# Twelve exponentials with row sums, one for each head, in place of one wide pass and one of sums, in an audio tower on one Trainium2 core

## Chip, core and metric

The kernel runs on one core of one Trainium2 chip. A core has five engines that run side by side, each through its own list of instructions: TensorE (PE in the profile, with PEld for its weight loads), VectorE (DVE), ScalarE (ACT), GpSimd (POOL) and SyncE (SP, which here only issues DMAs). They wait for one another by semaphores. The metric is the time of one execution on the device, in microseconds (us); lower is better.

## What is computed

The reference chooses 88 of 125 tokens in each of 32 batches, then does a layer of attention with integers and a layer of 16 experts, each behind a layer norm with a residual. The change lies in the attention's softmax, which is made with integers. `x` below are the scores of 12 heads, 88 rows by 88 columns for each batch:

```
def log_int_softmax(x, scale, bits=4):
    x_int = x / scale
    x_int = x_int - max(x_int, axis=-1)
    n = 30.0
    x0_int = floor(-0.6931 / scale)
    x_int = maximum(x_int, n * x0_int)
    q = floor(x_int / x0_int)
    r = x_int - x0_int * q
    z = r * (r + b_int) + c_int
    exp_int = maximum(floor(z * exp2(n - q)), 0.0)
    exp_sum = sum(exp_int, axis=-1)
    ratio = round(exp_sum / maximum(exp_int, 1.0))
    big = floor(log2(ratio)) ...          # to the nearest power of two
    return exp2(-clip(big, 0, 15))        # 0 where big >= 16
h = tokens(x)
h = h + attention(layernorm(h))
h = h + experts(layernorm(h))
```

`z * exp2(n - q)` is the exponential that the change is about, and `exp_sum` its sum over the 88 columns of a head.

## The kernel before

**Tiles.** The 2816 chosen tokens lie in 24 tiles of 128 rows (`NT`), three tiles for four batches; such a group of four batches is a quad, and there are 8 (`NQ`). The attention goes through the 24 tiles in `slot(st, n, q)`, once for each tile on each engine; `st % 3`, called `i` in the code, says which tile of its quad it is, and much of the side work hangs on it. In front of this stage the tokens are scored, ranked and gathered; behind it come steps of 256 rows through the experts and a last sum.

**A tile's softmax.** All tensors of it are 128 rows by 12 heads by 88 columns (1056 columns), and there is one copy of each. ScalarE writes the scores as 8-bit integers, `S_u` (L934). VectorE takes the maximum of each head, `negmx` (L1422), and the difference, `S_w` (L1427). ScalarE makes the quotient `S_g` (L1011), VectorE the remainder `S_rho` (L1461) and the power of two `S_pow` (L1464), ScalarE the square `S_sq` (L1039, 32-bit). Then VectorE makes the exponentials: `S_e = (S_sq + K_KK) * S_pow` (L1497, `K_KK` is a column of `kf` with one number for each partition, `S_pow` is read as 16-bit floats, `S_e` is 32-bit), and `esum`, the sums over each head (L1501). ScalarE makes `1 / S_e` in two steps, a reciprocal root (L1051) and a square (L1057), both written to `S_sq`. In the next slot VectorE multiplies it with the sums, `S_ratio` (L1446), and makes from it `S_rb` and `S_p` (L1451, L1455); a DMA issued by SyncE turns `S_p` into `pTs` (`turn_p`, L547), and TensorE multiplies that with the values (L1856).

**Order on VectorE** in a slot: `negmx`, `S_w`, `pr` (L1435); one half of the next quad's values (L1282) in third tiles, or `low_tail` (L342 and L343) in second tiles; `S_ratio`, `S_rb`, `S_p` of the tile before; `S_rho`, `S_pow`; side work of the norms and the routing; `S_e` and `esum`; and in second tiles `top_experts` (from L1350), which waits for the gate products of TensorE (L1780).

**Order on ScalarE** in a slot: `S_g`, in second tiles parts of the next quad's queries and keys (`quant_qk`, L926), the next tile's `S_u`, the outputs `o8` and `oq` (L1021, L1025), scaling or splitting of expert weights (L903 to L912), `S_sq`; then the reciprocal root as soon as `e_ready` says that `S_e` is there, in first and second tiles another `quant_qk` that waits for TensorE, and the second square, which raises `y_ready`.

**GpSimd** in first tiles splits expert weights into high and low halves (`low_pair`, L664: four operations in a row, two on `w1s` and two on `w2s`, the second of each over 64 partitions); in second tiles it casts queries and keys (L758), in third tiles values (L773), and in between it issues the rows' indirect DMAs (L765).

**SyncE** issues in a fixed order, among others, the turning of a quad's rows for the gate products (L523, after `low_tail`) ahead of `turn_p` in second tiles.

Of the kernel before, what the change touches and what calls it, by code (L numbers as in the profile page):

```python
# [6 lines left out]
ALU = mybir.AluOpType  # L7
ACT = mybir.ActivationFunctionType
AX = mybir.AxisListType.X
F32 = mybir.dt.float32  # L10
F16 = mybir.dt.float16
BF16 = mybir.dt.bfloat16
# [8 lines left out]
H, DH = 12, 16  # L21
# [41 lines left out]
def audio_tower(nc, x, tok_w, tok_b, w_qkv, b_qkv, w_proj, b_proj, sw_qkv, sw_proj, s_a1, s_attn,  # L63
                s_a2, s_a3, ffn_scale, gate_w, gate_b, w1, b1, w2, b2, out):
    ctx = ExitStack()
    with ctx:
        def sb(name, shape, dt):
            return ctx.enter_context(nc.sbuf_tensor(name, shape, dt))
# [4 lines left out]
        def sem(name):  # L73
            return ctx.enter_context(nc.semaphore(name))
# [58 lines left out]
        S_pow = sb("S_pow", [128, H, KEEP], I16)  # L133
        S_sq = sb("S_sq", [128, H, KEEP], F32)
        S_e = sb("S_e", [128, H, KEEP], F32)
# [4 lines left out]
        esum = sb("esum", [128, H], F32)  # L140
# [163 lines left out]
        def y_ps(n):  # L304
# [7 lines left out]
            scored score_ready diag_ready bcast tied ranked picked gathered evac_x stat_a stat_b var1 root1   # L312
            norm1 high1 low1 pool_steps x_turned xr_filled xr_drained qk_cast bias_rows v_cast
            scores_ready u_ready max_ready w_ready g_ready rho_ready pow_ready sq_ready e_ready
            sum_ready inv_root y_ready ratio_ready rb_ready p_ready p_turned o_ready
            o8_ready oq_ready proj_ready pr_a resid stats2
            dve_chain root2 var2 base_ready shift2 norm2 high2 low2 tT_drained turned ter_copied coeffs
            spread root_ready
# [5 lines left out]
        s = {n: sem(n) for n in names}  # L324
# [9 lines left out]
        K_UQ, K_X, K_IX, K_GB, K_C, K_NB2, K_KK, K_CO, K_TINY = range(9)  # L334

        def k(col):
            return kf[:, col:col + 1]
# [9 lines left out]
        def quad_at(st, phase):  # L347

            q = (st - phase) // 3
            return q if (st - phase) % 3 == 0 and 0 <= q < NQ else None  # L350
# [28 lines left out]
        def fill(*name):  # L379

            return FILLS[name]
# [755 lines left out]
        def _(dve):  # L1137
# [109 lines left out]
            for g in range(NQ):  # L1247
# [7 lines left out]
                for j in range(4):  # L1255
# [4 lines left out]
                                             accum_out=rank[:, b:b + 1]).then_inc(s["ranked"], 1)  # L1260
# [17 lines left out]
            def quant_v(q, h, at, bank=v_ps):  # L1278
                dve.wait_ge(s["xr_filled"], at + 1)
                if q:  # L1280
                    dve.wait_ge(s["v_cast"], 4 * q + (2 * h - 2))
                dve.tensor_tensor(v8[0:MAIN, 2 * h:2 * h + 2, :], bank, vA[0:MAIN, :].unsqueeze(1).broadcast_to([MAIN, 2, C]),  # L1282
                                  ALU.mult).then_inc(s["xr_drained"], 1)
# [46 lines left out]
            def low_tail(q):  # L1330

                dve.wait_ge(s["high2"], q + 1)
                low_halves(dve, rows[q % 3], tn, s["low2"])
# [82 lines left out]
            def slot(st, n, q):  # L1416
                i, nxt = st % 3, st // 3 + 1 < NQ
                m = n - 3
                if st < NT:
                    dve.wait_ge(s["u_ready"], n + 1)  # L1420
                    dve.wait_ge(s["w_ready"], n)
                    dve.tensor_reduce(negmx[:, :], S_u[:, :, :], AX, ALU.max, negate=True).then_inc(s["max_ready"], 1)  # L1422
                    dve.wait_ge(s["max_ready"], n + 1)
                    dve.wait_ge(s["rho_ready"], n)
                    dve.wait_ge(s["g_ready"], n)

                    dve.scalar_tensor_tensor(S_w[:, :, :], S_u[:, :, :], k(K_C),  # L1427
                                             negmx[:, :].unsqueeze(2).broadcast_to([128, H, KEEP]), ALU.add,
                                             ALU.add).then_inc(s["w_ready"], 1)
                if 3 <= st < NT + 3:  # L1430

                    dve.wait_ge(s["proj_ready"], n - 2)
                    if st >= 4:
                        dve.wait_ge(s["resid"], n - 3)
                    dve.tensor_tensor(pr8[:, :], proj_ps, pA[:, :], ALU.mult).then_inc(s["pr_a"], 1)  # L1435
                if nxt and i == 2:
                    quant_v(q + 1, 0, fill(st, "v", 0))
                if quad_at(st, TURN) is not None and quad_at(st, TURN) < TAILQ:
                    low_tail(quad_at(st, TURN))
                if 1 <= st <= NT:  # L1440

                    dve.wait_ge(s["y_ready"], n)
                    dve.wait_ge(s["sum_ready"], n)
                    if st >= 2:
                        dve.wait_ge(s["rb_ready"], n - 1)
                    dve.scalar_tensor_tensor(S_ratio[:, :, :], esum[:, :].unsqueeze(2).broadcast_to([128, H, KEEP]), 2.0 ** -MOST,  # L1446
                                             S_sq[:, :, :], ALU.max, ALU.mult).then_inc(s["ratio_ready"], 1)
                    dve.wait_ge(s["ratio_ready"], n)
                    if st >= 2:
                        dve.wait_ge(s["p_ready"], n - 1)  # L1450
                    dve.tensor_scalar(S_rb[:, :, :], S_ratio[:, :, :], RATIO_M, None, ALU.mult).then_inc(s["rb_ready"], 1)  # L1451
                    dve.wait_ge(s["rb_ready"], n)
                    if st >= 2:
                        dve.wait_ge(s["p_turned"], 16 * (n - 1))
                    dve.tensor_scalar(S_p[:, :, 0:KEEP], S_rb[:, :, :].bitcast(I16), -1, 0x7F80, ALU.bitwise_xor,  # L1455
                                      ALU.bitwise_and).then_inc(s["p_ready"], 1)
                if st < NT:

                    dve.wait_ge(s["g_ready"], n + 1)
                    dve.wait_ge(s["sq_ready"], n)  # L1460
                    dve.scalar_tensor_tensor(S_rho[:, :, :], S_g[:, :, :], k(K_X), S_w[:, :, :], ALU.mult,  # L1461
                                             ALU.subtract).then_inc(s["rho_ready"], 1)
                    dve.wait_ge(s["e_ready"], n)
                    dve.tensor_scalar(S_pow[:, :, :], S_g[:, :, :], 127.0 - MOST, 128.0, ALU.add, ALU.mult).then_inc(s["pow_ready"], 1)  # L1464
                if nxt and i == 2:
                    quant_v(q + 1, 1, fill(st, "v", 1))
                if quad_at(st, NORM) is not None:
                    norm_rows(quad_at(st, NORM))
                if 3 <= st < NT + 3:
                    dve.wait_ge(s["pr_a"], n - 2)  # L1470
                    dve.scalar_tensor_tensor(xsel[:, m, :], pr8[:, :], sc[:, 4:5], xsel[:, m, :], ALU.mult,
                                             ALU.add).then_inc(s["resid"], 1)
                if i == 1 and st // 3 + 2 < NQ:
                    norm_x(q + 2)
                if 3 <= st < NT + 3:
                    dve.wait_ge(s["resid"], n - 2)
                    dve.bn_stats(stb[:, m, :], xsel[:, m, :]).then_inc(s["stats2"], 1)
                if quad_at(st, COEFFS) is not None:
                    row_coeffs(quad_at(st, COEFFS))
                if quad_at(st, RANK) is not None:  # L1480
                    find_slots(quad_at(st, RANK))
                if quad_at(st, NORM) is not None and quad_at(st, NORM) >= TAILQ:
                    low_tail(quad_at(st, NORM))
                if st == 1:
                    dve.wait_ge(s["bias_steps"], 4)
                    dve.tensor_tensor(bias_hl[:, 1, :], bias_in[:, :], bias_hl[:, 0, :], ALU.subtract).then_inc(s["bias_steps"], 1)
                    proj_constants()
                    lower_parts(pB, p_rows)
                if st == 2:
                    route_constants()  # L1490
                if st < NT:

                    dve.wait_ge(s["sq_ready"], n + 1)
                    dve.wait_ge(s["pow_ready"], n + 1)
                    dve.wait_ge(s["inv_root"], n)
                    dve.wait_ge(s["sum_ready"], n)
                    dve.scalar_tensor_tensor(S_e[:, :, :], S_sq[:, :, :], k(K_KK), S_pow[:, :, :].bitcast(BF16), ALU.add,  # L1497
                                             ALU.mult).then_inc(s["e_ready"], 1)
                    dve.wait_ge(s["e_ready"], n + 1)
                    dve.wait_ge(s["ratio_ready"], n)  # L1500
                    dve.tensor_reduce(esum[:, :], S_e[:, :, :], AX, ALU.add).then_inc(s["sum_ready"], 1)  # L1501
                if quad_at(st, GATE) is not None:
                    top_experts(quad_at(st, GATE))
                if st == NT:
                    step_blocks(0)
                if st == NT + 1:
                    step_table(0)
# [136 lines left out]
            for q in range(NQ):  # L1644
                for m in range(TOPK):
                    for i in range(2):
                        n = 3 * q + i
# [341 lines left out]
```

## Time and profile before

| | |
|---|---|
| time, median of 3 runs | 658.82 us (656.61 to 659.18) |
| the profiled execution | 656.87 us |
| its span, first to last instruction | 655.1 us |
| busy in the span: DVE | 535.2 us (82%), 1380 instructions |
| busy in the span: ACT | 443.7 us (68%), 782 instructions |
| busy in the span: POOL | 402.9 us (62%), 450 instructions |
| busy in the span: PE | 369.4 us (56%), 3593 instructions |
| `S_e`, L1497, 24 times | 38.2 us busy, 1591 ns each in the mean |
| `esum`, L1501, 24 times | 30.1 us busy, 1253 ns each in the mean |

The span is one execution on the chip taken by the hardware profiler; the time of that execution is a little longer, since it holds what lies around the span. Busy shares are means over stages with different limits. A row of the timeline gives the start and the length of an instruction, both in us; on VectorE an instruction can be shown to start before the one ahead of it has ended, so the distance between two starts is what one of them costs, not its length. In brackets stands how long the engine was idle before, and who ended that. `DVE_READ_ACCUMULATOR` is the second instruction of an operation with `accum_out`. POOL stands for GpSimd, and its lengths hold the time in which it was held up.

### The profile page before, as it was taken

How to read it: one execution, taken by the hardware profiler on the slowest of the kernel's cores; microseconds unless marked ns; L12 is line 12 of the kernel's file. 1: busy time of each engine (PE TensorE's matmuls, PEld its weight loads, DVE VectorE, ACT ScalarE, POOL GpSimd, SP SyncE). 2: the span in 40 equal slices, each digit the busy share in tenths (PEclk: the TensorE clock that was granted, in tenths of full speed). 3: DMA queues.
4: the chain of work that ended last, by engine and by line, in shares of the span. 5: the costliest groups of instructions: out<-in, count | busy, mean ns of one | idle time of the engine just before them, and what ended most of it. 6: DMA issues, size and time to landing. Idle time of an engine off the chain costs nothing.

```text
span 655.1 us, 13415 instructions
## 1 busy us (share of the span) xinstructions
PE 369.4 (56%) x3593; PEld 236.0 (36%) x3593; DVE 535.2 (82%) x1380; ACT 443.7 (68%) x782; POOL 402.9 (62%) x450
## 2 busy tenths in 40 slices
PE   0598254072452633534536221278979999999264
PEld 0144112031130311312313111256757777777153
DVE  3688699679898897798998989669769998988566
ACT  0046657478767677677686765376878899998753
POOL 9773433431546487586785885477777777777600
PEclk9999555555555555555555555578989999999679
DMA  8546997786959969743422432466467776682098
GB/s 196 67 64 179 366 279 154 257 250 209 304 124 335 226 205 324 154 102 85 114 53 61 101 73 64 107 147 135 116 142 141 124 136 137 137 143 60 14 390 306
DMA packets 191976, 107.76 MB, mean 164 GB/s; under 512 B 137746, under 2 KB 186011, under 8 KB 191906
## 3 DMA queue, kind: packets, MB, share of 16 engines
q1 hardware_dynamic: 181634, 89.22, 56.2%
q0 software_dynamic: 10272, 17.70, 8.8%
q8 instruction: 33, 0.54, 0.4%
q14 instruction: 37, 0.30, 0.2%
HBM read 23.61 MB, written 60.67 MB: 129 GB/s over the span
## 4 chain that ended last, share of the span: by engine, by line
PE 27%; DVE 23%; SPq 13%; issue 13%; DMA 12%; ACT 8%; POOL 2%; DVEq 0%; POOLq 0%; ACTq 0%
PE pS L1925 8%; DMA pTs<-S_p 5%; PE pP L1925 5%; SPq L523 5%; PE pX L1943 4%; DVE S_e L1497 3%; DVE negmx L1422 3%; PE pO L1943 3%; SPq L611 2%; DMA w2s<-expert_rows 2%; SPq L514 2%; PE pS L1666 2%; DMA arena<-in_x_dram 2%; PE pS L1668 2%; DMA bias_rows_hl<-bias_hl 2%
## 5 line engine op out<-in xcount | busy, mean ns | idle before, releaser
L836 POOL DMA_INDIRECT expert_rows<-stage,dest x118 | 124.0, 1051 | 37.3 <-issue 29.6
L765 POOL DMA_INDIRECT region<-rows,slots x60 | 73.7, 1228 | 23.5 <-issue 16.3
L758 POOL CAST arena<-arena 128x384 bf16<-128x384 int8 x42 | 27.0, 643 | 70.0 <-ACT arena L926 69.3
L1843 PE MATMUL pP<-WpT,oq 128*128 128x192 bf16 x72 | 15.9, 359 | 74.0 <-ACT oq L1025 69.2
L1710 PE MATMUL pX<-arena,WA 128*128 128x384 f16 x86 | 34.9, 509 | 39.1 <-ACT arena L926 28.2
L765 POOL DMA_INDIRECT region<-arena,slots x36 | 45.5, 1265 | 18.4 <-issue 11.2
L926 ACT ACTIVATE arena<-pX,qkB,qkA 128x384 int8<-128x384 f32 x43 | 28.4, 661 | 41.6 <-PE pX L1710 41.6
L664 POOL TENSOR_TENSOR w1s<-stage,w1s 128x768 f16<-128x768 f32 (+1 forms) x16 | 33.8, 2113 | 32.9 <-ACT w2s L912 32.3
L1856 PE MATMUL pO<-pTs,vq 88*32 88x96 bf16 (+1 forms) x576 | 12.5, 238 | 71.5 <-DMA pTs<-S_p 71.3
L1497 DVE SCALAR_TENSOR_TENSOR S_e<-S_sq,kf,S_pow 128x1056 f32<-128x1056 f32 x24 | 38.2, 1591 | 16.7 <-ACT S_sq L1039 16.6
L1011 ACT ACTIVATE S_g<-S_w,kf 128x1056 int16<-128x1056 uint16 x24 | 30.3, 1264 | 27.7 <-DVE S_w L1427 27.7
L1051 ACT ACTIVATE S_sq<-S_e,kf 128x1056 f32<-128x1056 f32 x24 | 28.1, 1171 | 26.0 <-DVE S_e L1497 25.7
L1628 DVE TENSOR_SCALAR arena<-pS 128x512 f32<-128x512 f32 x59 | 40.4, 685 | 4.8 <-PE pS L1925 3.6
L1446 DVE SCALAR_TENSOR_TENSOR S_ratio<-esum,S_sq 128x1056 uint16<-128x1056 f32 x24 | 30.9, 1287 | 9.8 <-ACT S_sq L1057 9.8
L1856 PEld LDWEIGHTS pO<-pTs,vq 88*32 88x32 bf16 x576 | 8.6, 118 | 80.7 <-DMA pTs<-S_p 80.4
L1737 PE MATMUL pS<-arena 32*96 32x88 bf16 (+1 forms) x576 | 33.3, 280 | 5.7 <-ACT S_u L934 4.7
L1843 PEld LDWEIGHTS pP<-WpT,oq 128*128 128x128 bf16 x72 | 7.8, 130 | 78.5 <-ACT oq L1025 71.5
L1943 PE MATMUL pX<-w2s,stage 128*128 x264 | 32.6, 250 | 3.8 <-ACT stage L1086 3.0
L1925 PE MATMUL pS<-arena,w1s 128*128 128x256 f16 x224 | 34.0, 283 | 0.0
L1422 DVE TENSOR_REDUCE negmx<-S_u 128x12 f32<-128x1056 int8 x24 | 29.8, 1243 | 4.7 <-ACT S_u L934 4.7
L1461 DVE SCALAR_TENSOR_TENSOR S_rho<-S_g,kf,S_w 128x1056 int16<-128x1056 int16 x24 | 32.6, 1358 | 1.3 <-ACT S_g L1011 1.3
L1427 DVE SCALAR_TENSOR_TENSOR S_w<-S_u,kf,negmx 128x1056 uint16<-128x1056 int8 x24 | 32.4, 1349 | 0.8
(428 smaller groups left out, 1434.6 us busy)
## 6 DMA issues: line engine op xcount, KB each, us to landing
region<-zrow SPq DMA_DIRECT2D x11, 3200.0 KB, 12.2
w1s<-expert_rows SPq DMA_DIRECT2D x16, 384.0 KB, 8.0
stage<-in_L_ffn_w_dram SPq DMA_DIRECT2D x16, 192.0 KB
stage<-in_L_ffn_w_dram SPq DMA_DIRECT2D x32, 96.0 KB
w2s<-expert_rows SPq DMA_DIRECT2D x8, 384.0 KB, 11.7
arena<-in_x_dram SPq DMA_DIRECT2D x4, 672.0 KB
expert_rows<-stage,dest POOLq DMA_INDIRECT x118
out_dram<-xsel SPq DMA_DIRECT2D x8, 198.0 KB
```

The costliest lines, as they stand in the source:

```text
L523: sp.dma_start(xTr[:, :, 128 * i:128 * i + 128], rows[q % 3][:, i, 0:2 * C], transpose=True).then_inc(s["turned"], 16)
L664: pool.tensor_tensor(ws[rows, kind + 1, two, :], st[rows, :, at:at + width], ws[rows, kind, two, :], ALU.subtract).then_inc(s["stage_low"], 1)
L765: pool.indirect_dma_start(region_rows, bass.IndirectOffsetOnAxis(ap=slots[q % 3][:, i, m:m + 1], axis=0), rows[q % 3][:, i, :].bitcast(I16 ...
L836: pool.indirect_dma_start(y_dram, bass.IndirectOffsetOnAxis(ap=dest[(st - 7) % 8][:, j:j + 1], axis=0), ysb[b][:, j, :], None, bounds_chec ...
L1422: dve.tensor_reduce(negmx[:, :], S_u[:, :, :], AX, ALU.max, negate=True).then_inc(s["max_ready"], 1)
L1461: dve.scalar_tensor_tensor(S_rho[:, :, :], S_g[:, :, :], k(K_X), S_w[:, :, :], ALU.mult, ALU.subtract).then_inc(s["rho_ready"], 1)
L1497: dve.scalar_tensor_tensor(S_e[:, :, :], S_sq[:, :, :], k(K_KK), S_pow[:, :, :].bitcast(BF16), ALU.add, ALU.mult).then_inc(s["e_ready"], 1)
L1628: dve.tensor_scalar(lin[r], hidLC[r], -6.0 * XS * WS, 8.0 * XS * WS, ALU.max, ALU.min).then_inc(s["l_done"], 1)
L1710: ins = pe.matmul(bank[:, 0:384], W[:, 128 * c:128 * c + 128], xT[:, kind, :], start=n == 0, stop=n == 2)
L1737: ins = pe.matmul(pS[rows, j, KEEP * c:KEEP * c + width], qT[r][blk, c, at:at + m], keys, start=True, stop=True)
L1925: ins = pe.matmul(dst, w1s[:, kind, bass.ds(k_, 1), 128 * window:128 * window + 128].rearrange("p o f -> p (o f)"), rhs, start=n == 0, sto ...
L1943: ins = pe.matmul(y_ps(st - 5)[:, j, :], lhs, w2s[:, kind, bass.ds(k_, 1), :].rearrange("p o f -> p (o f)"), start=n == 0, stop=n == 4)
```

## The change

`S_e` is no longer made in one operation over 12 heads and 1056 columns but in twelve, one for each head, of 88 columns. Each has an `accum_out`, in which VectorE leaves the sum of what it wrote, so that `esum` comes out column by column with no pass of its own. The semaphore `sum_ready` is gone, and what waited for it waits for `e_ready`, which is now raised by the last of the twelve, behind its sum. The wait for `ratio_ready`, which keeps `esum` from being overwritten while the tile before still needs it, stands ahead of the first piece.

```
                     dve.wait_ge(s["y_ready"], n)
-                    dve.wait_ge(s["sum_ready"], n)
+                    dve.wait_ge(s["e_ready"], n)
...
                     dve.wait_ge(s["inv_root"], n)
-                    dve.wait_ge(s["sum_ready"], n)
-                    dve.scalar_tensor_tensor(S_e[:, :, :], S_sq[:, :, :], k(K_KK), S_pow[:, :, :].bitcast(BF16), ALU.add,
-                                             ALU.mult).then_inc(s["e_ready"], 1)
-                    dve.wait_ge(s["e_ready"], n + 1)
                     dve.wait_ge(s["ratio_ready"], n)
-                    dve.tensor_reduce(esum[:, :], S_e[:, :, :], AX, ALU.add).then_inc(s["sum_ready"], 1)
+                    for h in range(H):
+                        ins = dve.scalar_tensor_tensor(S_e[:, h, :], S_sq[:, h, :], k(K_KK), S_pow[:, h, :].bitcast(BF16),
+                                                       ALU.add, ALU.mult, accum_out=esum[:, h:h + 1])
+                    ins.then_inc(s["e_ready"], 1)
```

## Rows read from the trace of the kernel before

**Rows 1.** Busy time by stage: start to end, length, engines, clock, DMA share, GB/s.

```profile
70.00:405.00 335.00, 134.80 (x1663) 70.57 (x1663) 288.02 (x506) 235.46 (x292) 196.71 (x181) 0.50 0.67 182
```

**Rows 2.** Chain that ended last, 153 to 379 us: start, us, what.

```profile
153.08 1.33 DVE S_e L1497
...
293.24 2.19 DVE S_e L1497
...
299.49 0.72 DVE arena L342
...
300.70 1.18 SPq L523
...
376.68 1.75 DVE S_e L1497
```

**Rows 3.** Waits of VectorE, 70 to 405 us: total, times, longest.

```profile
DVE arena L1350 <- PE pX L1780: 8.6, 6, 2.0
```

**Rows 4.** Timeline of VectorE in tile 5: start, us, instruction, tiles, idle before.

```profile
153.08 1.32 DVE L1497 SCALAR_TENSOR_TENSOR S_e<-S_sq,kf,S_pow 128x1056 f32<-128x1056 f32 x1 [0.65 <-ACT S_sq L1039]
...
155.60 1.24 DVE L1422 TENSOR_REDUCE negmx<-S_u 128x12 f32<-128x1056 int8 x1
```

**Rows 5.** Timeline of VectorE, two small operations with accumulators, 416 us.

```profile
416.35 0.23 DVE L1533 SCALAR_TENSOR_TENSOR ejunk<-ends,pcol,ones_e 128x16 f32<-128x16 f32 x1
...
416.66 0.08 DVE L1534 DVE_READ_ACCUMULATOR ejunk<-ends,pcol,nbf 128x1 f32 x1
```

**Rows 6.** Timeline of VectorE, the first and fourth rank of a group, 44 us.

```profile
43.49 0.34 DVE L1258 SCALAR_TENSOR_TENSOR S_e<-pO,early,S_sq 125x125 f32<-125x125 f32 x1
...
44.29 0.34 DVE L1258 SCALAR_TENSOR_TENSOR S_e<-pO,early,S_sq 125x125 f32<-125x125 f32 x1
```

**Rows 7.** Timeline of VectorE, two dot products of the scores, 9 us.

```profile
8.61 0.35 DVE L1152 CUSTOM_DVE_ANT_0 S_sq<-arena,early 125x192 f32<-125x192 f32 x1
...
8.89 0.35 DVE L1152 CUSTOM_DVE_ANT_0 S_sq<-arena,early 125x192 f32<-125x192 f32 x1
```

**Rows 8.** Timeline of GpSimd and VectorE in tile 12, a first tile.

```profile
247.55 1.66 POOL L664 TENSOR_TENSOR w1s<-stage,w1s 128x768 f16<-128x768 f32 x1
248.14 2.19 DVE L1497 SCALAR_TENSOR_TENSOR S_e<-S_sq,kf,S_pow 128x1056 f32<-128x1056 f32 x1 [1.07 <-ACT S_sq L1039]
...
249.28 2.54 POOL L664 TENSOR_TENSOR w1s<-stage,w1s 64x768 f16<-64x768 f32 x1
```

**Rows 9.** Groups of GpSimd by line and shape: busy us, mean ns, idle before.

```profile
L664 POOL TENSOR_TENSOR w2s<-stage,w2s 128x384 f16<-128x384 f32 x8 | 7.4, 922 | 0.6
```

**Rows 10.** Line 342, VectorE's: shortest, median and longest ns.

```profile
L342 DVE TENSOR_TENSOR rows<-tn,rows x5: 358/799/801, 211.2 to 428.6; 128x192 f16<-128x192 f32 x5
```

**Rows 11.** Timeline of VectorE and GpSimd in tile 13, and two later instructions.

```profile
259.49 0.44 DVE L1455 TENSOR_SCALAR S_p<-S_rb 128x1056 int16<-128x1056 int16 x1
259.57 0.71 POOL L758 CAST arena<-arena 128x384 bf16<-128x384 int8 x1 [2.19 <-ACT arena L926]
259.83 1.56 DVE L1461 SCALAR_TENSOR_TENSOR S_rho<-S_g,kf,S_w 128x1056 int16<-128x1056 int16 x1
...
264.10 0.50 POOL L758 CAST arena<-arena 128x384 bf16<-128x384 int8 x1
...
276.24 1.30 DVE L1461 SCALAR_TENSOR_TENSOR S_rho<-S_g,kf,S_w 128x1056 int16<-128x1056 int16 x1
```

**Rows 12.** Timeline of ScalarE at the start of tile 16, a second tile.

```profile
299.25 1.27 ACT L1011 ACTIVATE S_g<-S_w,kf 128x1056 int16<-128x1056 uint16 x1 [1.09 <-DVE S_w L1427]
```

**Rows 13.** Timeline at the end of tile 23: root on ScalarE, ratio on VectorE.

```profile
404.06 1.18 ACT L1051 ACTIVATE S_sq<-S_e,kf 128x1056 f32<-128x1056 f32 x1 [2.46 <-DVE S_e L1497]
...
406.39 1.26 DVE L1446 SCALAR_TENSOR_TENSOR S_ratio<-esum,S_sq 128x1056 uint16<-128x1056 f32 x1 [0.81 <-ACT S_sq L1057]
```

**Rows 14.** Timeline of ScalarE at the end of tile 0: root and second square.

```profile
83.54 1.18 ACT L1051 ACTIVATE S_sq<-S_e,kf 128x1056 f32<-128x1056 f32 x1 [1.19 <-DVE S_e L1497]
...
86.45 1.07 ACT L1057 ACTIVATE S_sq<-S_sq 128x1056 f32<-128x1056 f32 x1
```

More of the change, by code:

```diff
@@ L314, in audio_tower @@
             scores_ready u_ready max_ready w_ready g_ready rho_ready pow_ready sq_ready e_ready
-            sum_ready inv_root y_ready ratio_ready rb_ready p_ready p_turned o_ready
+            inv_root y_ready ratio_ready rb_ready p_ready p_turned o_ready
             o8_ready oq_ready proj_ready pr_a resid stats2
```

## The prediction

> **What bounds the kernel now.** I read the busy time by stage first, then the chain of waits, then the waits of VectorE. In the stage of the 24 attention tiles, from 70 to 405 us, VectorE is busy 288 of 335 us, ScalarE 235, GpSimd 197 and TensorE 135 [rows 1]: VectorE is the fullest engine, and this is the only stage that the diff touches. Full is not yet bound, so the chain has to say which of its instructions count. From about 142 us on it repeats every three tiles (a quad). Call them first, second and third tile by `st % 3` = 0, 1, 2. From a first tile's `S_e` (L1497) it runs through `esum` and, in the next slot, `negmx`, `S_w`, `pr` and `low_tail` (L342, L343) to the DMA queue that turns the rows (L523) [rows 2] and, behind it, `pTs`; a third tile's `S_e` is on it too, and the `negmx` behind it. A second tile's is not: there VectorE waits for the gate products of L1780 instead, six times, up to 2.0 us [rows 3]. The chain names `S_e` in tiles 5 to 21 twelve times, six first and six third tiles; the first and the last are shown [rows 2]. Tile 23's end is taken up below. Before 142 us it runs in the DMA queue.
>
> **Removed.** One `S_e` of 1056 columns and one sum. Where nothing disturbs them, the next instruction, `negmx`, starts 2.52 us after `S_e` did [rows 4].
>
> **Added.** Twelve pieces of 88 columns, each of which is two instructions here, the operation and a read of the accumulator. What counts is the distance from one start to the next. The nearest row has the same operation, a scalar read from a column and an accumulator, all in SBUF, with 16 columns: two of them in 0.31 us, 0.155 each [rows 5]. The same with 125 columns, one input in PSUM: three in 0.80 us, 0.267 each [rows 6]. The two differ by 1.03 ns per column, so 88 columns take 0.155 + 72 x 0.00103 = 0.229 us, of which some 0.14 is no streaming. Twelve take 2.75 us: 0.23 us more than the pair. The bounds: the dot products of the scores, another operation that also leaves a sum but has no scalar column, run at 0.28 us for 192 columns [rows 7], so 0.28 - 104 x 0.00103 = 0.173 for 88, 2.07 for twelve, 0.45 less than the pair. If the 0.08 us of the accumulator read [rows 5] were not hidden, 0.31 each, 3.7 us, 1.2 more than the pair. I take 0.229, since rows 5 and 6 have the operation itself and agree.
>
> **What POOL does with the gaps.** This is the larger term. `S_e` reads two tensors from SBUF, and in first tiles it meets GpSimd's weight splitting (L664, four operations in a row). At 247.55 us GpSimd's first runs 1.66 us; `S_e` starts at 248.14 and lasts 2.19 instead of 1.32 [rows 4, 8], so it waited 0.87, which fits its having started to stream only when GpSimd was done at 249.21. GpSimd's second, issued at 249.28, ends at 251.82, that is 1.49 us after `S_e` ended, though it is shown as 2.54 [rows 8]: each held the other off for a whole instruction. Its third takes 0.92 alone [rows 9], its fourth, over half the partitions, by the ratio of the first two 0.92 x 1.49 / 1.66 = 0.83. After `S_e` GpSimd has a wide opening, since `esum` and `negmx` read one tensor each and do not stop it.
>
> Does GpSimd get in between two pieces that follow one another with no wait? The trace has such a place [rows 11]: `S_p` starts at 259.49, GpSimd's cast is issued at 259.57 and is held up (0.71 us, a later one 0.50), and `S_rho`, which follows `S_p` at 259.83, takes 1.56 instead of the 1.30 of a later tile: the cast slipped in between the two, and VectorE paid for it. A piece leaves 0.14 us open behind every 0.09 of streaming. So I expect that piece 1 waits for GpSimd's first operation as `S_e` did, and that each of the other three takes the next opening: stalls of 0.87, 1.49 - 0.14 = 1.35, 0.92 - 0.14 = 0.78 and 0.83 - 0.14 = 0.69, in all 3.69 us. Before, the same path paid 0.87 in `S_e` and 0.44 in L342, which met GpSimd's last operation (0.80 against 0.36 [rows 10]); GpSimd will then be done by that time, and L342 gets its 0.44 back. A first tile thus becomes longer by 3.69 - 1.31 + 0.23 = 2.61 us.
>
> **What is late next.** `e_ready` is now raised behind the last accumulator read, 2.75 + 0.08 = 2.83 us after the first piece's start, and no longer 1.35: ScalarE's reciprocal root starts 1.5 us later without any stall. In the middle tiles this is hidden: its `S_g` waited 1.09 us for `S_w` behind a first tile's square [rows 12], against 1.5 - 0.2 = 1.3 now, but `S_g` is then late by 0.2 us and on no chain, which goes through `low_tail`. In tile 23 nothing covers it: `S_ratio` there waits for ScalarE already, 0.81 us, at the end of `S_e`, root, square [rows 13]: the full 1.5. In tile 0, GpSimd's last operation (0.69) and the 1.5 make 2.2; the root ended at 84.72, and the square at 86.45 stood behind a quantization of 0.67 that waited for TensorE [rows 14], so 86.45 - 0.67 - 84.72 = 1.06 is cover, and 1.1 us reach `S_p` and the DMA queue behind it. The waits dropped on VectorE's own semaphores cost nothing of note: 0.1 us a tile is within the 2.52.
>
> **The sum.** Six first tiles x 2.61 = 15.7; six third tiles x 0.23 = 1.4; tile 23 1.5; tile 0 1.1: 19.7 us. The profiled execution took 656.87 us for a span of 655.1, so 676.6. It lies 1.95 below the median shown; between the two bases I give 677.5 us.
>
> **The rivals.** (a) *GpSimd does not get in.* If VectorE, with the next piece always queued, keeps what the two share, a first tile costs 0.23 like a third: 12 x 0.23 + 1.5 + 0.4 (tile 0: 1.5 - 1.06) = 4.7, 661.6 us. For it: a piece's gap is short, and rows 11 show one opening only. Against it: that one opening is of the same kind. (b) *GpSimd gets in, but pieces cost 0.173.* Stalls 3.9, a first tile 2.15 longer, a third 0.45 shorter: 12.9 - 2.7 + 0.8 + 0.5 = 11.5, 668.4 us. (c) *Faster: pieces at 0.173 and no openings.* The one thing that decides is the distance between starts: under 2.52 / 12 = 0.21 us a tile is shorter. 12 x -0.45 + 0.8 in tile 23 = -4.6, 652.3 us. For it speaks rows 7; against it rows 5 and 6, which read a scalar column as the pieces do. (d) *Nothing seen:* a wait for the turning DMA takes the place of the stalls in first tiles too. Against it: that DMA is issued behind `low_tail` on this very chain [rows 2]; about 657 to 660.
>
> On (c) the Trainium skill has a rule, in "VectorE: DVE Perf Modes", section "The TRN2 errata": an operation between SBUF tiles costs 58 cycles and one per element at 0.96 GHz. By it twelve pieces would take an estimated 1.83 us and the wide pair 2.32, a saving of about 0.5 us a tile, some 650 us in all. The trace does not agree with the 58 cycles for this operation: rows 5 give 0.155 us for 16 columns where the rule has 0.077. The same section says that many small tiles pay the fixed part each time, which is what rows 5 and 6 show.
>
> **How the numbers follow.** Forecast 0.62, (a) 0.17, (b) 0.08, (c) 0.08, (d) 0.05. A measurement of this kernel can tell about 0.5%, 3.3 us, from no change. The forecast, (b) and the upper half of (a), which lies right at that bound, are slower: 0.80; the rest of (a) and (d) are the same: 0.12; (c) is faster: 0.08. The range reaches down to (a), 661, and up to 688: a first tile that loses another 1.2 us (accumulator reads not hidden) in all six would add 7, and third tiles that let GpSimd's casts in some more.
>
> **What would show it.** Right: the distance between pieces 0.22 to 0.24 us where nothing disturbs; in first tiles one or two pieces between GpSimd's four operations, and single pieces that last 1 us and more; L664's second operation at 1.5 to 1.6 instead of 2.54, L342 at 0.36 in all tiles; `S_ratio` of tile 23 idle some 2.3 us. Wrong: pieces in one unbroken row in first tiles with GpSimd's second operation longer than 2.5 us (then a), or a distance of 0.17 (then b or c). What would overturn the sum is a chain that leaves VectorE in first tiles.

## The result, and the profile after

The kernel with twelve pieces takes 677.04 us (median, 674.98 to 677.65), the one before 659.0 us beside it: a ratio of 1.028 (95% interval 1.0254 to 1.0305), 18.0 us more. The forecast was 677.5. The profiled execution took 674.98 us for a span of 673.2, so 18.1 us more than the one that the sum was made against.

The page of after has these totals and, among its groups, that of the pieces. `S_e` is L1498 now, and lines behind it are one less than before.

```profile
span 673.2 us, 13919 instructions
PE 367.9 (55%) x3593; PEld 234.2 (35%) x3593; DVE 560.6 (83%) x1908; ACT 443.6 (66%) x782; POOL 379.6 (56%) x450
...
L1498 DVE SCALAR_TENSOR_TENSOR S_e<-S_sq,kf,S_pow 128x88 f32<-128x88 f32 x288 | 97.4, 402 | 15.8 <-ACT S_sq L1039 15.6
```

VectorE has 25 us more and GpSimd 23 us less of busy time, with the same instructions on GpSimd. The stage of the 24 tiles, in windows as in [rows 1] and with 19 us added to its end, says the same:

```profile
70.00:424.00 354.00, 135.48 (x1679) 70.88 (x1675) 315.39 (x1037) 235.35 (x292) 175.36 (x183) 0.50 0.63 171
```

VectorE went from 288 to 315 us, GpSimd from 197 to 175, and TensorE and ScalarE stayed. So GpSimd was held up less and VectorE more. The timeline of after shows where, in tiles 5, 12, 14 and 23 (of the pieces of one kind some stand). The first row below is before's, in tile 12; the others are after's.

```profile
255.04 0.55 DVE L343 TENSOR_TENSOR rows<-tn,rows 128x384 f16<-128x384 f32 x1
```

```profile
156.23 0.31 DVE L1498 SCALAR_TENSOR_TENSOR S_e<-S_sq,kf,S_pow 128x88 f32<-128x88 f32 x1 [0.68 <-ACT S_sq L1039]
...
158.31 0.31 DVE L1498 SCALAR_TENSOR_TENSOR S_e<-S_sq,kf,S_pow 128x88 f32<-128x88 f32 x1
...
158.78 0.31 DVE L1498 SCALAR_TENSOR_TENSOR S_e<-S_sq,kf,S_pow 128x88 f32<-128x88 f32 x1
159.01 0.08 DVE L1498 DVE_READ_ACCUMULATOR S_e<-S_sq,kf,S_pow 128x1 f32 x1
159.01 1.25 DVE L1422 TENSOR_REDUCE negmx<-S_u 128x12 f32<-128x1056 int8 x1
...
253.88 3.35 POOL L664 TENSOR_TENSOR w1s<-stage,w1s 128x768 f16<-128x768 f32 x2 [0.93 <-ACT w2s L912]
...
254.89 0.73 DVE L1498 SCALAR_TENSOR_TENSOR S_e<-S_sq,kf,S_pow 128x88 f32<-128x88 f32 x1 [1.06 <-ACT S_sq L1039]
...
255.55 1.78 DVE L1498 SCALAR_TENSOR_TENSOR S_e<-S_sq,kf,S_pow 128x88 f32<-128x88 f32 x1
...
257.27 1.05 DVE L1498 SCALAR_TENSOR_TENSOR S_e<-S_sq,kf,S_pow 128x88 f32<-128x88 f32 x1
257.31 1.89 POOL L664 TENSOR_TENSOR w2s<-stage,w2s 128x384 f16<-128x384 f32 x2
...
258.25 1.05 DVE L1498 SCALAR_TENSOR_TENSOR S_e<-S_sq,kf,S_pow 128x88 f32<-128x88 f32 x1
...
259.23 0.30 DVE L1498 SCALAR_TENSOR_TENSOR S_e<-S_sq,kf,S_pow 128x88 f32<-128x88 f32 x1
...
261.08 1.24 DVE L1422 TENSOR_REDUCE negmx<-S_u 128x12 f32<-128x1056 int8 x1
...
264.18 0.54 DVE L343 TENSOR_TENSOR rows<-tn,rows 128x384 f16<-128x384 f32 x1
...
288.42 0.88 DVE L1498 SCALAR_TENSOR_TENSOR S_e<-S_sq,kf,S_pow 128x88 f32<-128x88 f32 x1
288.55 1.26 POOL L773 CAST vq<-arena 96x192 bf16<-96x192 int8 x4
...
289.24 0.37 DVE L1498 SCALAR_TENSOR_TENSOR S_e<-S_sq,kf,S_pow 128x88 f32<-128x88 f32 x1
...
425.54 1.26 DVE L1446 SCALAR_TENSOR_TENSOR S_ratio<-esum,S_sq 128x1056 uint16<-128x1056 f32 x1 [2.09 <-ACT S_sq L1057]
```

In tile 5, where nothing disturbs, two pieces lie (158.78 - 158.31) / 2 = 0.235 us apart, and over all twelve of such a tile it is 0.232; `negmx` starts 159.01 - 156.23 = 2.78 us after the first piece, against 2.52 [rows 4]. In tile 12, the tile of [rows 8], the first four distances are 0.66, 1.72, 0.98 and 0.98 us, and from the fifth on they are 0.23: each of the first four pieces stands until one of GpSimd's four operations is done, and GpSimd starts the next one between two pieces. The stalls are these distances less 0.232 each: 0.43, 1.49, 0.75 and 0.75, in all 3.42 us; `negmx` starts 261.08 - 254.89 = 6.19 us after the first piece, where 2.78 would do. All seven first tiles from 3 to 21 have 6.19 to 6.24 there; before they had 2.94 to 3.40. The end of L343 lies 264.72 - 254.89 = 9.83 us behind the first piece's start in tile 12, and lay 255.59 - 248.14 = 7.45 us behind the wide pass's [rows 8]: 2.38 us more. In the third tile 14 the first piece is held 0.82 - 0.23 = 0.59 us by GpSimd's casts of values (L773). In tile 23 the idle time of `S_ratio` is 2.09 us instead of 0.81 [rows 13].

GpSimd's own side of it: L664 by source, from 120 to 410 us (shortest, median, longest ns), the answer to the 2.54 us of [rows 8], and L342 of VectorE by tile, the answer to [rows 10].

```profile
L664 POOL TENSOR_TENSOR w1s<-stage,w1s x14: 1628/1634/1637, 123.8 to 391.3; 128x768 f16<-128x768 f32 x7, 64x768 f16<-64x768 f32 x7
L664 POOL TENSOR_TENSOR w2s<-stage,w2s x14: 902/906/910, 127.2 to 394.0; 128x384 f16<-128x384 f32 x7, 64x384 f16<-64x384 f32 x7
...
L342 DVE TENSOR_TENSOR rows<-tn,rows x5: 348/387/392, 219.7 to 447.8; 128x192 f16<-128x192 f32 x5
```

From tile 3 on no operation of L664 is held up any more, within 10 ns, and L342 no longer meets them.

**Where the 18.1 us lie.** The starts of `S_e` and of what follows it, after less before, in us:

| stretch | forecast | measured |
|---|---|---|
| up to `S_e` of tile 0 | - | 0.7 |
| tile 0, `S_e` to `S_ratio` | 1.1 | 1.0 |
| tiles 1, 2 and 4, to the next `S_e` | 0 | 0.97 + 0.26 + 1.23 = 2.5 |
| tile 3, to the next `S_e` | 0 | -1.1 |
| six first tiles, `S_e` to the end of L343 | 15.7 | 2.84 + 2.84 + 2.38 + 2.40 + 2.38 + 2.84 = 15.7 |
| behind these, end of L343 to L1350 | 0 | -4.8 in the first three, +1.3 in the last three |
| six third tiles, `S_e` to `negmx` | 1.4 | 0.26 + 0.30 + 0.47 + 0.47 + 0.46 + 0.33 = 2.3 |
| tile 23, `S_e` to `S_ratio` | 1.5 | 1.6 |
| behind tile 23 | 0 | -1.0 |

The right column adds up to 18.2 by these rounded values; the span says 18.1.

### The profile page after: what moved, and what is told of

Same layout as the page of the kernel before. It is cut to its first block and busy times, and to the rows that moved or that the text cites. A ratio compares the mean times of both kernels' runs of the same rounds, so it can differ in the third digit from the quotient of the medians.

```text
span 673.2 us, 13919 instructions
## 1 busy us (share of the span) xinstructions
PE 367.9 (55%) x3593; PEld 234.2 (35%) x3593; DVE 560.6 (83%) x1908; ACT 443.6 (66%) x782; POOL 379.6 (56%) x450
## 5 line engine op out<-in xcount | busy, mean ns | idle before, releaser
L1498 DVE SCALAR_TENSOR_TENSOR S_e<-S_sq,kf,S_pow 128x88 f32<-128x88 f32 x288 | 97.4, 402 | 15.8 <-ACT S_sq L1039 15.6
L765 POOL DMA_INDIRECT region<-arena,slots x36 | 43.7, 1214 | 21.3 <-issue 11.6
L664 POOL TENSOR_TENSOR w1s<-stage,w1s 128x768 f16<-128x768 f32 (+1 forms) x16 | 27.4, 1711 | 37.5 <-ACT w2s L912 36.9
L1924 PE MATMUL pS<-tEb,w1s 128*128 128x256 f16 x118 | 32.8, 278 | 0.0
```

The lines of the kernel that those rows point to most:

```text
L765: pool.indirect_dma_start(region_rows, bass.IndirectOffsetOnAxis(ap=slots[q % 3][:, i, m:m + 1], axis=0), rows[q % 3][:, i, :].bitcast(I16 ...
L1498: ins = dve.scalar_tensor_tensor(S_e[:, h, :], S_sq[:, h, :], k(K_KK), S_pow[:, h, :].bitcast(BF16), ALU.add, ALU.mult, accum_out=esum[:, ...
L1924: ins = pe.matmul(dst, w1s[:, kind, bass.ds(k_, 1), 128 * window:128 * window + 128].rearrange("p o f -> p (o f)"), rhs, start=n == 0, sto ...
```

## The experiments

**The theory** was that of the forecast: the openings between pieces hand GpSimd a turn each, and this is most of the loss. **The first rival** was length: the pieces take longer by themselves, and the reciprocal root comes late, so that the loss would be there without GpSimd too. **The second rival** was the accumulator reads: the twelve extra instructions, and not the twelve starts, cost the time. Lines in the experiments differ by up to ten from those of before. "Before" beside each is the kernel before on the same chip.

### GpSimd's splitting moved out of the way (e1, e2)

The four operations of L664 go from the first tile's slot to the second tile's, behind `e_ready`, and the load that follows them one slot later; e1 is the changed kernel with this, e2 the kernel before with it.

```
-                if i == 0 and st < NT:
-                    low_pair(q)
...
                         for c in range(2 * HC):
+                            if c == 5:
+                                pool.wait_ge(s["e_ready"], n + 1)
+                                low_pair(q)
                             cast_qk(st, rn, c)
...
-                if i == 1 and q + 2 < E // 2:
+                if i == 2 and q + 2 < E // 2:
```

> The twelve pieces, with GpSimd's weight splitting moved from behind the start of a first tile to behind the exponentials of a second tile (and the load that waits for it one slot later). If the openings between the pieces are the cost, no piece of a first tile is held up: S_e to negmx falls from 6.19 to 2.8 us in first tiles and the time falls from 677 to 655 to 662 us; it stands 4.5 to 6 us above the same move made to the kernel before. If the pieces themselves or the late reciprocal root are the cost, it stays some 15 to 18 us above it.

> The kernel before, with the same move of GpSimd's weight splitting. Openings: the wide pass of a first tile loses its wait of 0.4 to 0.9 us and the low halves behind it their 0.44 us, 5 to 8 us over six first tiles, of which the turning DMA gives part back: 650 to 656 us. If GpSimd's part in it is small, 657 to 660 us.

Measured: e1 702.57 us (ratio 1.067), e2 693.33 (1.055), before 657.55. Both expectations failed on the time by more than 30 us. The first tiles did what was meant, 2.78 us from `S_e` to `negmx` in e1 and 2.52 in e2, so no stall; but the load, a slot later, stood in SyncE's queue in front of the turning of `S_p`. The chain of e2 shows it, and the waits of its VectorE (in us, times, longest) what came of it:

```profile
265.36 3.40 SPq L480
...
279.54 0.61 SPq L486
...
280.24 1.51 SPq L547
```

```profile
DVE S_ratio L1450 <- ACT S_sq L1061: 35.3, 7, 11.1
```

For 280.24 - 265.36 = 14.9 us the chain runs through load DMAs (L480 to L486) ahead of `turn_p` (L547), and `S_ratio`, which waited 9.8 us for ScalarE in all before, now waits 35.3. The two are 9.2 us apart, but in kernels that another queue bounds; this tells nothing of the 18 us.

### GpSimd's splitting cut to nearly nothing (e6, e7)

The same order of everything, but each of L664's operations handles 16 columns for each expert in place of 768 or 384. Left out are the low halves of the expert weights in all other columns; four DMAs in tiles 17, 18, 20 and 21 put zeros in their place. e6 is the changed kernel with this, e7 the kernel before with it.

```
-                    pool.tensor_tensor(ws[rows, kind + 1, two, :], st[rows, :, at:at + width], ws[rows, kind, two, :],
+                    pool.tensor_tensor(ws[rows, kind + 1, two, 0:16], st[rows, :, at:at + 16], ws[rows, kind, two, 0:16],
                                        ALU.subtract).then_inc(s["stage_low"], 1)
```

> The twelve pieces, with GpSimd's four operations of the weight splitting cut to 16 columns of each expert at their old place; the other columns of the low halves are zeroed by four DMAs in tiles 17 to 21 (so the low halves are left out of the result). Openings: no piece of a first tile waits, S_e to negmx 2.8 us in all tiles without GpSimd's casts; the time stands 4 to 6 us above the same cut made to the wide pass. If the pieces' own cost or the late root is what counts, it stands some 18 us above it.

> The kernel before with the same cut (low halves left out in the same way). Its stalls of 0.4 to 0.9 us in the wide pass and 0.44 in the low halves of a first tile go: 650 to 656 us. Without them the distance between this and the twelve pieces is the pieces' own cost, 4 to 6 us if openings are the rest.

Measured: e6 660.2 us (658.14 to 663.84; ratio 1.0041, 1.0018 to 1.0065), e7 653.65 (651.56 to 655.31; ratio 0.9933, 0.991 to 0.9957), before 657.48. First tiles take 2.78 and 2.52 us from `S_e` to `negmx`. In e6 the longest of the pieces, by source, is 881 ns (the first piece of tile 14, a third tile, beside the casts), where after has 1783:

```profile
L1502 DVE SCALAR_TENSOR_TENSOR S_e<-S_sq,kf,S_pow x288: 297/304/881, 82.8 to 407.5; 128x88 f32<-128x88 f32 x144
```

What follows: the pieces cost 18.0 us with GpSimd's splitting and 660.2 - 653.65 = 6.55 us without it. So some 11.5 of the 18 us need these four operations, and length alone does not hold; by the intervals of e6 and e7 the 6.55 is known to about 2 us. It was expected at 4 to 6 and is the cost that rival (a) of the forecast put at 4.7; the next experiment shows a part of it.

### The late root alone (e3)

The kernel before, with ScalarE's root waiting for the sums, so that it comes as late as behind the pieces and VectorE's work is unchanged.

```
-                    act.wait_ge(s["e_ready"], n + 1)
+                    act.wait_ge(s["sum_ready"], n + 1)
```

> The kernel before, with ScalarE's reciprocal root waiting for the sums as well, which makes it 1.2 us later in each tile and changes nothing else. If the late root is hidden but in tile 23: 1.3 us more in all, 659 to 661 us, the same within what can be told. If it is what costs in the middle tiles, up to 15 us more.

Measured: 660.33 us against 657.55, ratio 1.0038 (1.0024 to 1.0052), 2.8 us. `S_ratio` of tile 23 stands idle as long as in after:

```profile
408.58 1.26 DVE L1446 SCALAR_TENSOR_TENSOR S_ratio<-esum,S_sq 128x1056 uint16<-128x1056 f32 x1 [2.09 <-ACT S_sq L1057]
```

That is 1.28 of the 2.8; 0.7 and 0.4 lie in tiles 1 and 4, the second tiles of the first two quads, where it was not foreseen. In tile 0 `S_ratio` comes only 0.02 us later after `S_e`. From tile 5 on the root's delay is hidden, as forecast, but for 0.4 us between L343 and L1350 of tile 16, which was not followed up.

### How many openings (e4, e9, e5)

The kernel before, `S_e` in 2, 4 or 12 pieces without accumulators, and the sums in one pass as before. The diff of e4; e9 has 3 in place of 6, e5 has 1.

```
-                    dve.scalar_tensor_tensor(S_e[:, :, :], S_sq[:, :, :], k(K_KK), S_pow[:, :, :].bitcast(BF16), ALU.add,
-                                             ALU.mult).then_inc(s["e_ready"], 1)
+                    for h in range(0, H, 6):
+                        ins = dve.scalar_tensor_tensor(S_e[:, h:h + 6, :], S_sq[:, h:h + 6, :], k(K_KK),
+                                                       S_pow[:, h:h + 6, :].bitcast(BF16), ALU.add, ALU.mult)
+                    ins.then_inc(s["e_ready"], 1)
```

> The kernel before, with the wide pass cut into two halves of 528 columns, without accumulators, and the sums as before. Openings: GpSimd's second operation goes between the halves in first tiles, 1.35 us of stall there, 0.13 for one more start, 0.44 saved in the low halves behind it: 1.0 us in each of six first tiles, 0.1 to 0.3 in third tiles, together 5 to 8 us more. If only the number of starts counts: 0.13 us a tile on twelve tiles, 1.6 us, not to be told from no change.

> The kernel before with the wide pass in four pieces of 264 columns, without accumulators, and the sums as before. Openings: three of them are enough for GpSimd's other three operations, so a first tile is held up as with twelve pieces (3.7 us, S_e to negmx some 6.5 us), and three more starts cost 0.4 us in every tile: 672 to 677 us. If each start costs alike, the time lies on the line between two halves (663.8) and twelve pieces with a wide sum (691.1): 669 us.

> Twelve pieces without accumulators, and the wide pass of sums behind them as before. If the accumulator reads are hidden (0.01 us a piece), a piece still takes 0.22 us, the sum 1.2 us comes on top and the stalls of first tiles are those of the change: 1.1 us a tile on twelve tiles more than the change, 686 to 692 us. If it is the accumulator reads that make a piece long, a piece takes some 0.15 us and the time stays near 677 to 681.

Measured from `S_e` to `negmx`, in us; the stall of a first tile is the second column less the first:

| pieces of `S_e` | undisturbed | first tiles | stall | time | before |
|---|---|---|---|---|---|
| 1 (before) | 2.52 | 2.94 to 3.40 | 0.4 to 0.9 | | |
| 2 (e4) | 2.65 | 4.44 to 4.91 | 1.8 to 2.3 | 663.84, ratio 1.009 (1.0067 to 1.0112) | 657.55 |
| 4 (e9) | 2.90 | 6.02 | 3.1 | 671.06, ratio 1.020 (1.0172 to 1.0224) | 658.05 |
| 12 (e5) | 3.95 | 7.04 | 3.1 | 691.08, ratio 1.049 (1.0439 to 1.0536) | 657.48 |

The timelines of e4, e9 and e5 in a first tile, and of e5 in an undisturbed tile ahead of it (here one row stands for all pieces):

```profile
250.47 3.70 DVE L1498 SCALAR_TENSOR_TENSOR S_e<-S_sq,kf,S_pow 128x528 f32<-128x528 f32 x2 [1.06 <-ACT S_sq L1039]
...
254.21 1.25 DVE L1503 TENSOR_REDUCE esum<-S_e 128x12 f32<-128x1056 f32 x1
```

```profile
253.18 4.81 DVE L1498 SCALAR_TENSOR_TENSOR S_e<-S_sq,kf,S_pow 128x264 f32<-128x264 f32 x4 [1.06 <-ACT S_sq L1039]
...
258.02 1.25 DVE L1503 TENSOR_REDUCE esum<-S_e 128x12 f32<-128x1056 f32 x1
```

```profile
159.99 2.74 DVE L1498 SCALAR_TENSOR_TENSOR S_e<-S_sq,kf,S_pow 128x88 f32<-128x88 f32 x12 [0.65 <-ACT S_sq L1039]
162.76 1.25 DVE L1503 TENSOR_REDUCE esum<-S_e 128x12 f32<-128x1056 f32 x1
...
266.02 5.84 DVE L1498 SCALAR_TENSOR_TENSOR S_e<-S_sq,kf,S_pow 128x88 f32<-128x88 f32 x12 [1.06 <-ACT S_sq L1039]
...
271.89 1.25 DVE L1503 TENSOR_REDUCE esum<-S_e 128x12 f32<-128x1056 f32 x1
```

What follows: the undisturbed time grows with the pieces, the stall grows from one piece to two and to four and then stays. Four is the number of GpSimd's operations: there are no more to let in. A loss that came from length alone would have gone on along a line. It is the stall that tells the two apart, not e9's time: 671.06 us lies 0.9 under the range of the openings and 2.1 over the 669 of equal starts. Its stall is 3.1 us and not the 3.7 expected (6.02 for 6.5 us from `S_e` to `negmx`), and what is given back behind L343 (below; 4.0 us in e9) was not in the range. e4 and e5 came out within theirs. And e5 settles the second rival: without accumulator reads its twelve pieces take 2.77 us from the first start to the sums, 0.231 each, as with them. The reads add nothing that shows here, and the starts are what is paid: by the column of undisturbed tiles (3.95 - 2.52) / 11 = 0.13 us for each one more.

### A place where splitting hurts less (e8, e10, e11)

In the kernel before, ScalarE's own splitting, for which GpSimd's waits, moves behind the square `S_sq` in first tiles (e8); then GpSimd's last two operations (e10) or last three (e11) also wait until `low_tail` is through.

```
-                if i == 0 and 3 <= st < NT:
-                    split_pair(q)
...
                     act.activation(S_sq[:, :, :], S_rho[:, :, :], ACT.Square, bias=k(K_NB2)).then_inc(s["sq_ready"], 1)
+                if i == 0 and 3 <= st < NT:
+                    split_pair(q)
```

```
+                    if done == 2 and tail is not None:
+                        pool.wait_ge(s["low2"], 2 * tail + 2)
```

The second is e10's; e11 has `done == 1`. `tail` is the quad whose low halves come in the next slot; where there is none, nothing more is waited for.

> The kernel before, with ScalarE's splitting of weights moved behind its square S_sq in first tiles, so that GpSimd's operations come after the wide pass has begun and S_sq does not wait for the splitting. Openings as understood: the wide pass starts about 1 us sooner in first tiles and loses its wait, but GpSimd's operations then hold up S_w and the low halves behind it by some 2 us instead of 0.44: 654 to 658 us, a little faster or the same.

> As the splitting behind the square (656), with GpSimd's third and fourth operation also held back until VectorE's low halves L342 and L343 are written, in the quads that have them. If GpSimd's operations cost where they meet VectorE on the chain, the 1.4 us that these two lost goes to S_ratio and S_rho, which are not on it: L343 ends 7.0 us after S_e began, 648 to 655 us. If the splitting behind them makes S_p late for the turning DMA, no gain: 656 to 660 us.

> The same with three of the four operations held back, so that S_w also goes free: L343 ends 6.2 us after S_e began. 646 to 654 us if S_ratio, S_rho and the casts of GpSimd behind them have the room; slower than the one before if they have not, since 3.2 us of GpSimd then fall between S_ratio and S_rho.

Measured: e8 656.15 us, ratio 0.9973 (0.9953 to 0.9993); e10 652.43, 0.9933 (0.9911 to 0.9956); e11 651.98, 0.9925 (0.9903 to 0.9946). In e8 the stall is gone from `S_e`, 2.50 to 2.52 us, but three of the four operations now meet `S_w`, L342 and L343:

```profile
250.86 2.43 DVE L1427 SCALAR_TENSOR_TENSOR S_w<-S_u,kf,negmx 128x1056 uint16<-128x1056 int8 x1
...
252.25 2.79 POOL L664 TENSOR_TENSOR w2s<-stage,w2s 128x384 f16<-128x384 f32 x2
...
253.48 0.79 DVE L342 TENSOR_TENSOR rows<-tn,rows 128x192 f16<-128x192 f32 x1
254.19 1.26 DVE L343 TENSOR_TENSOR rows<-tn,rows 128x384 f16<-128x384 f32 x1
```

From `S_e` to the end of L343 it is 8.38 us, against 6.98 to 7.45 before, 7.0 us more in six tiles; that the time is no worse comes from another stretch, as shown below. e10 has 7.2 there, and e11 6.10, the least. The first row is of before, the others are e11's:

```profile
235.90 1.88 DVE L1497 SCALAR_TENSOR_TENSOR S_e<-S_sq,kf,S_pow 128x1056 f32<-128x1056 f32 x1
```

```profile
234.22 1.89 DVE L1500 SCALAR_TENSOR_TENSOR S_e<-S_sq,kf,S_pow 128x1056 f32<-128x1056 f32 x1
...
245.32 1.30 DVE L1500 SCALAR_TENSOR_TENSOR S_e<-S_sq,kf,S_pow 128x1056 f32<-128x1056 f32 x1
...
247.07 1.64 POOL L666 TENSOR_TENSOR w1s<-stage,w1s 128x768 f16<-128x768 f32 x1 [1.21 <-ACT w2s L915]
...
249.11 1.32 DVE L1430 SCALAR_TENSOR_TENSOR S_w<-S_u,kf,negmx 128x1056 uint16<-128x1056 int8 x1
...
250.61 0.35 DVE L342 TENSOR_TENSOR rows<-tn,rows 128x192 f16<-128x192 f32 x1
250.88 0.55 DVE L343 TENSOR_TENSOR rows<-tn,rows 128x384 f16<-128x384 f32 x1
251.57 1.63 POOL L666 TENSOR_TENSOR w1s<-stage,w1s 64x768 f16<-64x768 f32 x1 [2.87 <-DVE rows L343]
...
256.16 1.26 DVE L1449 SCALAR_TENSOR_TENSOR S_ratio<-esum,S_sq 128x1056 uint16<-128x1056 f32 x1 [4.73 <-ACT S_sq L1060]
```

One operation runs beside `esum` and `negmx`, which read one tensor each, and three behind L343. In this tile neither engine holds the other; in tiles 6, 9, 15, 18 and 21 one of the three is still held, by some 0.9 us. e11 is faster than both kernels, by 5 us than before and 25 than after; e10 and e11 can't be told apart. Against before, this gain is not that of the freed stretch. Up to the end of L343 e11 saves 6.7 us in six first tiles, and between there and L1350 it loses 8.0: the `S_ratio` above stands for 4.73 us until ScalarE's second square is done, where before it stood for 2.14. What e8, e10 and e11 share is that the square `S_sq` no longer stands behind the splitting. From tile 11's `S_e` to tile 12's it is 245.32 - 234.22 = 11.10 us in e11, against 248.14 - 235.90 = 12.24 before, and the six third tiles from 5 to 20 give 7.2 us in each of the three. Against e8, which has the square as early, e10 and e11 gain some 3 us by their ratios, of the 7.0 and 13.7 us by which L343 ends sooner in them: a stall of this stretch is worth only a part of its length, and e6 and e7 are the runs that put a price on the openings.

## Why the prediction was right, point by point

**The distance between pieces** was given as 0.229 us and is 0.232, drawn from rows with 16 and 125 columns. That the accumulator read is hidden was taken from [rows 5] and held up in e5. Rivals (b) and (c) fall with it, and so does the bound of 0.31. By the 58 cycles of the Trainium skill's page "VectorE: DVE Perf Modes", section "The TRN2 errata", a piece would take an estimated (58 + 88) / 0.96 = 152 ns. The trace does not agree: it shows 232 for a piece of this operation.

**The openings** were the term that decided, and they came as described: one piece for each of GpSimd's operations, in all seven first tiles from 3 on. The stretch from `S_e` to the end of L343 grew by 15.7 us in six tiles, as given, but two sizes behind this differ and cancel. The stalls are 3.42 us and not 3.69, since the first piece waits 0.43 and not 0.87; and what was subtracted as paid before, 0.87 in `S_e`, was 0.42 to 0.88 from tile to tile, 0.65 in the mean. GpSimd's operations over half the partitions were taken as 1.49, the time from the end of `S_e` to their own, and as 0.83 by ratio from it; they last 1.63 and 0.90, within 10 ns of those over all partitions. That forecast and measurement both come to 15.7 is luck. The Trainium skill, "SBUF — State Buffer", section "Who interferes with whom", says that a VectorE instruction with two SBUF inputs contends with a GpSimd instruction that reads SBUF, and that the pair of ports they share is an exclusive lock. The trace agrees: a piece, 0.232 us when undisturbed, takes 0.98 or 1.72 us, until the operation is done.

**Rival (a)**, that GpSimd does not get in, is refuted by the rows of tile 12 and by e6 and e7: without these operations the change costs 6.55 us and with them 18.0.

**Third tiles** were under-sized: 2.3 us for 1.4. Of the 0.9, 0.2 is the pieces' own cost, 0.26 us a tile for 0.23. GpSimd's casts of values get in between pieces as well, which the forecast named for its range and left out of its sum.

**The late root**: tile 23 has 1.6 for 1.5; its `S_ratio` stands idle for 2.09 us and not some 2.3, since the pieces' own 0.3 us come off that. Tile 0 has 1.0 for 1.1, but it is not the root's alone: with the root late and VectorE unchanged (e3) it is 0.02 there. In after two of GpSimd's operations hold up the first two pieces of tile 0, `negmx` starts 1.02 us later after `S_e`, and VectorE's path and ScalarE's reach `S_ratio` equally late. The step that failed is that no second tile pays: tiles 1 and 4 lost 0.97 and 1.23 us, of which e3 shows 0.7 and 0.4 from the late root alone.

**What the sum did not have.** The turning of the rows took back part of the stalls. By SyncE's DMA queue, before and then after, in the same tile:

```profile
206.59 1.21 SPq L499 DMA_DIRECT2D region<-zrow  x1
212.50 6.48 SPq L523 DMA_TRANSPOSE early<-rows  x3
```

```profile
211.53 1.19 SPq L499 DMA_DIRECT2D region<-zrow  x1
220.64 4.17 SPq L523 DMA_TRANSPOSE early<-rows  x3
```

The three transposes started 5.9 us behind the issue of a fill with zeros before, and 9.1 us behind it after, and took 2.3 us less. Over six quads this and what follows it gave back 4.8 - 1.3 = 3.5 us: rival (d) had the turning DMA take the place of all of the stalls, and it took this part. That the fill was further along, and so in the way of less, is read from the trace and was not tried. With 1.1 us taken back in tile 3, where the chain ran in the DMA queue as the forecast said, and 1.0 behind tile 23, it stands against what the sum lacked, 2.5 in tiles 1, 2 and 4, 0.7 ahead of tile 0 and 0.9 in third tiles. So 19.7 for 18.1 is a sum whose large term was right and whose left-out ones nearly cancelled, and that 677.5 lies within half a microsecond of the measured 677.04 is luck. The 11.5 us that go with GpSimd's operations fit it: six times the 3.69 - 1.31 of the forecast is 14.3, less 3.5 is 10.8. What the 0.7 us ahead of tile 0 and the 1.0 behind tile 23 are was not settled.

## What to carry to other kernels

When a wide operation is cut into pieces, count two things, each from rows: the starts, which cost the fixed part of every piece whether or not a pass is saved, and the openings, of which each hands a waiting engine a turn on what the two share. Here a wide operation with two inputs in SBUF, beside a row of GpSimd operations, waited once; in pieces it waited once for each of them, up to their number. Then look at what lies behind the longer stretch: a stall ahead of a DMA can be partly given back by it, and moving work off a contended place can cost many times the stall if a queue is passed on the way (e2, 36 us). And price such a move by the whole time: in e11 the stretch that was freed gave 6.7 us, and the next wait took back 8.0.

## What was not expected of the hardware

That the turns alternate so strictly: in all seven first tiles from 3 on exactly one piece came between two of GpSimd's operations, although the next piece was always queued, and the stall is 3.1 us with four pieces as with twelve. That a GpSimd operation over 64 partitions takes as long as over 128 (L664, 1628 to 1637 ns for both shapes of `w1s`). And that the alternation is not general: in the third tile 14 the first piece is held up for 0.59 us while the group of four casts (L773) runs 1.26 in all, and the next two pieces are held by 0.07 each. The four casts last 351 to 383 ns each and overlap, and the second ends at 289.19 us, just ahead of the second piece's start at 289.24, so that two of them seem to pass before a piece does; this was not tried.
